# Second top-k: two tiles searched by bits on ScalarE instead of one, ties on GpSimd

### What is the reference?

```python
qkv = src @ in_proj_w.T + in_proj_b                      # dense attention, 16 heads of 8
attn = softmax(q @ k.T / sqrt(8)); dense = (attn @ v) @ out_proj_w.T + out_proj_b
Q, K, V = src @ Qp_w.T + Qp_b, src @ Kp_w.T + Kp_b, src @ Vp_w.T + Vp_b
aw = softmax(Q @ K.T / 8)                                # 512 x 512
topv, topi = top_k(aw, 102)                              # of each row
sparse_attn = zeros.at[topi].set(topv)
sparse_attn = sparse_attn / (sum(sparse_attn) + 1e-9)
sparse = sparse_attn @ V
x = layernorm(src + sig * dense + (1 - sig) * sparse)
```

### What was edited?

Tile 0 joins tile 1 on ScalarE: 62 tests instead of 31, the two tiles alternating, so that each tile has its own column in the small tiles and GpSimd updates one while ScalarE tests the other. VectorE's best-of-eight search is left with tiles 2 and 3, in steps 2 to 39. Of the handling of equal values, marking them and adding them to the kept set moves from VectorE to GpSimd; counting and the running sum stay on VectorE, now for two tiles. The `keep` of tiles 2 and 3 moves ahead of the output product of the dense attention, and so do the turns of tiles 0 and 1, to the last step that has a turn; their products with V move behind the output product. The tests end at step 30 instead of 26.

```diff
--- before.py
+++ after.py
@@ -64,8 +64,8 @@
 TOP_PIECES = 2 * KEEP_ROUNDS
 
 EARLY, LATE = (0, 1), (2, 3)
-TOP_TILES = ((0,), LATE)
-BIT_TILE = 1
+TOP_TILES = LATE
...
-FIRST_TOP, LAST_TOP = 2, 36
-FIRST_TEST, LAST_TEST = 2, 27
-SPARSE_EARLY = 33
+FIRST_TOP, LAST_TOP = 2, 40
+FIRST_TEST, LAST_TEST = 2, 31
...
@@ -186,16 +185,18 @@
...
+        tied = [sb(f"tied{b}", [P, SEQ]) for b in BIT_TILES]
+        order = [sb(f"order{b}", [P, SEQ]) for b in BIT_TILES]
...
@@ -249,25 +246,23 @@
 
         def sparse_sides():
 
-            tops = [(h, n) for h in range(2) for n in range(TOP_PIECES)]
-            cost = [len(TOP_TILES[h]) for h, n in tops]
             out = {0: [("project_v", "B"), ("sparse_v", "B")], 1: [("sparse_scores", "B")]}
-            for n, arg in enumerate(tops):
-                step = FIRST_TOP + sum(cost[:n]) * (LAST_TOP - FIRST_TOP) // sum(cost)
-                out.setdefault(step, []).append(("top", arg))
-                if arg == (0, TOP_PIECES - 1):
-                    first_kept = step
+            for n in range(TOP_PIECES):
+                step = FIRST_TOP + n * (LAST_TOP - FIRST_TOP) // TOP_PIECES
+                out.setdefault(step, []).append(("top", n))
             for n in range(TESTS):
-                step = FIRST_TEST + n * (LAST_TEST - FIRST_TEST) // TESTS
-                out.setdefault(step, []).append(("test", n))
-                out.setdefault(step, []).append(("level", n))
-            for n, name in enumerate(("least", "ties", "last_kept")):
-                out.setdefault(LAST_TEST + 1 + n, []).append((name, 0))
-            out.setdefault(first_kept, []).append(("sparse_keep", (0,)))
-            out.setdefault(LAST_TEST + 4, []).append(("sparse_keep", (1,)))
-            for i in EARLY:
-                out.setdefault(SPARSE_EARLY + 2 * i, []).append(("sparse_turn", i))
-                out.setdefault(SPARSE_EARLY + 2 * i + 1, []).append(("sparse_out", i))
+                for b in BIT_TILES:
+                    step = FIRST_TEST + (2 * n + b) * (LAST_TEST - FIRST_TEST) // (2 * TESTS)
+                    out.setdefault(step, []).append(("test", (n, b)))
+                    out.setdefault(step, []).append(("level", (n, b)))
+            for b in BIT_TILES:
+                for n, name in enumerate(("least", "ties", "last_kept")):
+                    out.setdefault(LAST_TEST + 2 * n + b, []).append((name, b))
+                out.setdefault(LAST_TEST + 6 + b, []).append(("sparse_keep", (b,)))
+            last = max(TURN_AT)
+            out.setdefault(last, []).extend(("sparse_turn", i) for i in EARLY)
+            out.setdefault(last, []).append(("sparse_keep", LATE))
+            out.setdefault(last + 2, []).extend(("sparse_out", i) for i in EARLY)
             out.setdefault(max(TURN_AT) + 1, []).append(("project_out", "B"))
             return out
 
@@ -306,7 +301,6 @@
                     piece("sparse_qk", k)
                 attention(k, core, piece)
                 if k == "B":
-                    piece("sparse_keep", LATE)
                     piece("early_out", k)
                     for name in ("sparse_turn", "sparse_out"):
                         for i in LATE:
...
@@ -352,38 +346,57 @@
             for g in range(G):
                 pool.memset(mpad[g][:, :, :], 0.0).then_inc(sem("mpad_zero"), 1)
 
-            pool.memset(cand[:, :], START).then_inc(sem("cand_ready"), 1)
+            pool.memset(cand[:, :], START).then_inc(sem("cand_ready"), 2)
             level_steps = Steps(pool, "level_steps")
             level_steps.did(pool.memset(unit[:, :], START))
 
-            def update_level(n):
+            def update_level(n, b):
 
                 def did(ins):
                     level_steps.did(ins)
                     level_steps.wait()
 
-                pool.wait_ge(sem("test_done"), n + 1)
+                col = slice(b, b + 1)
+                pool.wait_ge(sem("test_done"), 2 * n + b + 1)
...
+                        pool.tensor_scalar(floor[:, col], level[:, col], normal[:, col], None, ALU.mult
                                            ).then_inc(sem("floor_ready"), 1)
+
+            def mark_ties(b):
+
+                pool.wait_ge(sem("least_ready"), b + 1)
+                pool.tensor_scalar(tied[b][:, :], E[:, BIT_TILES[b], :], least[:, b:b + 1], None, ALU.is_equal
+                                   ).then_inc(sem("tied_ready"), 1)
+
+            pool_ties = Steps(pool, "pool_ties")
+
+            def keep_ties(b):
+
+                pool.wait_ge(sem("ordered"), b + 1)
+                pool_ties.did(pool.tensor_scalar(order[b][:, :], order[b][:, :], ties_left[:, b:b + 1], None, ALU.is_le))
+                pool_ties.wait()
+                pool_ties.did(pool.tensor_tensor(order[b][:, :], order[b][:, :], tied[b][:, :], ALU.mult))
+                pool_ties.wait()
+                pool.tensor_tensor(W[:, BIT_TILES[b], :], W[:, BIT_TILES[b], :], order[b][:, :], ALU.add
+                                   ).then_inc(sem("last_kept"), 1)
 
             def setup():
 
...
+                    update_level(*k)
+                elif name == "least":
+                    mark_ties(k)
+                elif name == "last_kept":
+                    keep_ties(k)
                 elif name == "turn" and k in ("F1", "F2"):
...
@@ -710,9 +727,10 @@
                 elif name == "test":
 
                     act.wait_ge(sem("sp_exp"), T)
-                    act.wait_ge(sem("cand_ready"), k + 1)
-                    act.activation(junk[:, 0, :], E[:, BIT_TILE, :], ACT.Sign, bias=cand[:, 0:1], scale=-LIFT,
-                                   accum_out=signs[:, 0:1]).then_inc(sem("test_done"), 1)
+                    n, b = k
+                    act.wait_ge(sem("cand_ready"), 2 * n + b + 1)
+                    act.activation(junk[:, b, :], E[:, BIT_TILES[b], :], ACT.Sign, bias=cand[:, b:b + 1], scale=-LIFT,
+                                   accum_out=signs[:, b:b + 1]).then_inc(sem("test_done"), 1)
                 elif name == "sparse_turn":
                     act.wait_ge(sem("sp_T"), k + 1)
                     act.activation(ET[:, k, :, :], wide[k].rearrange("p (t q) -> p t q", t=T), ACT.Copy
@@ -818,39 +836,37 @@
                     dve.wait_ge(sem("w_in"), DMA * W_DMAS)
                     own_masks()
 
-            half_steps = [Steps(dve, f"sparse_steps{h}") for h in range(2)]
-
-            def top(h, n):
+            top_steps = Steps(dve, "top_steps")
+
+            def top(n):
 
                 round_, replace = divmod(n, 2)
                 whole, left = round_ < KEEP // 8, KEEP % 8
-                steps = half_steps[h]
                 from_ = W if round_ else E
-                tiles = TOP_TILES[h]
                 if n == 0:
-                    dve.wait_ge(sem("sp_exp"), TOP_TILES[h][-1] + 1)
+                    dve.wait_ge(sem("sp_exp"), T)
                 else:
-                    steps.wait()
+                    top_steps.wait()
                 if not whole and replace:
-                    steps.did(dve.memset(top8[:, tiles[0]:tiles[-1] + 1, left:8], -1.0))
-                    steps.wait()
+                    top_steps.did(dve.memset(top8[:, TOP_TILES[0]:TOP_TILES[-1] + 1, left:8], -1.0))
+                    top_steps.wait()
+                for i in TOP_TILES:
+                    if replace:
+                        top_steps.did(dve.match_replace(W[:, i, :], top8[:, i, :], from_[:, i, :], -1.0))
+                    else:
+                        top_steps.did(dve.max(top8[:, i, :], from_[:, i, :]))
+
+            scale_steps = Steps(dve, "scale_steps")
+
+            def keep(tiles):
+
+                if tiles == LATE:
+                    top_steps.wait()
+                else:
+                    dve.wait_ge(sem("last_kept"), tiles[0] + 1)
                 for i in tiles:
-                    if replace:
-                        steps.did(dve.match_replace(W[:, i, :], top8[:, i, :], from_[:, i, :], -1.0))
-                    else:
-                        steps.did(dve.max(top8[:, i, :], from_[:, i, :]))
-
-            scale_steps = Steps(dve, "scale_steps")
-
-            def keep(tiles):
-
-                if tiles == (BIT_TILE,):
-                    dve.wait_ge(sem("last_kept"), 1)
...
@@ -863,32 +879,27 @@
 
             tie_steps = Steps(dve, "tie_steps")
 
-            def least_kept():
-
-                dve.wait_ge(sem("floor_ready"), 1)
-                tie_steps.did(dve.scalar_tensor_tensor(W[:, BIT_TILE, :], E[:, BIT_TILE, :], floor[:, 0:1], E[:, BIT_TILE, :],
+            def least_kept(b):
+
+                i = BIT_TILES[b]
+                dve.wait_ge(sem("floor_ready"), b + 1)
+                tie_steps.did(dve.scalar_tensor_tensor(W[:, i, :], E[:, i, :], floor[:, b:b + 1], E[:, i, :],
                                                        ALU.is_lt, ALU.max))
                 tie_steps.wait()
-                tie_steps.did(dve.tensor_reduce(least[:, :], W[:, BIT_TILE, :], AX.X, ALU.min))
-
```

(102 more changed lines are left out.)

### What did one profiled run look like?

How to read it: one execution, slowest core, us unless ns; L and a number is a source line. 1 busy time by engine, 2 the same in 40 slices (tenths; PEclk the granted TensorE clock), 3 DMA queues, 4 the chain that set the end, 5 groups by cost and what they waited for, 6 DMA issues and landing times.

```text
span 277.0 us, 4502 instructions; the slowest of 8 cores (274.4 to 277.0 us)
## 1 busy us (share of the span) xinstructions
PE 238.3 (86%) x1732; PEld 141.0 (51%) x1732; DVE 192.8 (70%) x421; ACT 128.2 (46%) x257; POOL 42.1 (15%) x118
## 2 busy tenths in 40 slices
PE   7779999999988999995989976786864799799994
PEld 2338666766644546351555544445432555455653
DVE  5496677677420466489999999999999940352745
ACT  2404566566561060526666957775533226114014
POOL 4100004000000203001333342432200000010130
PEclk9986999999995999997555979997997559999999
DMA  6800000000000000000000000000000000000000
GB/s 138 251 1 2 0 2 1 2 4 0 2 0 0 2 0 0 2 0 1 0 1 2 1 0 2 0 2 0 4 0 0 0 2 1 0 2 0 1 0 21
DMA packets 1638, 3.13 MB, mean 11 GB/s; under 512 B 336, under 2 KB 1232, under 8 KB 1616
## 3 DMA queue, kind: packets, MB, share of 16 engines
q1 hardware_dynamic: 1616, 2.83, 4.0%
HBM read 2.70 MB, written 0.13 MB: 10 GB/s over the span
## 4 chain that ended last, share of the span: by engine, by line
PE 52%; DVE 38%; ACT 3%; issue 3%; POOL 1%; DMA 1%; DVEq 0%
DVE mpad L813 12%; PE low L490 11%; PE sbank L466 9%; DVE W L839 9%; PE pv L524 8%; DVE top L841 8%; PE low L434 3%; PE sbank L434 3%; PE low L639 3%; PE low L441 2%; PE sbank L597 2%; PE low L561 1%; PE pv L510 1%; PE sbank L627 1%; PE low L446 1%
## 5 line engine op out<-in xcount | busy, mean ns | idle before, releaser
L665 ACT ACTIVATE pT<-low 128x512 f32<-128x512 f32 x128 | 70.1, 593 | 59.3 <-PE low L490 58.5
L490 PE MATMUL low<-qp,kx 32*128 32x256 f32 x512 | 95.1, 458 | 0.5 <-ACT pT L665 0.5
L466 PE MATMUL sbank<-kx,qm 32*128 32x512 f32 x256 | 82.2, 741 | 14.5 <-DVE mpad L813 13.5
L813 DVE TENSOR_REDUCE mpad<-sbank 128x2 f32<-128x1024 f32 x64 | 77.4, 1218 | 18.7 <-PE sbank L466 18.5
L490 PEld LDWEIGHTS low<-qp,kx 32*128 32x128 f32 x512 | 63.3, 214 | 9.5 <-ACT pT L665 3.0
L466 PEld LDWEIGHTS sbank<-kx,qm 32*128 32x128 f32 x256 | 24.3, 209 | 37.8 <-DVE mpad L813 23.4
L524 PE MATMUL pv<-pT,vp 128*32 128x256 f32 x512 | 38.0, 423 | 1.2 <-DVE ctxt L790 1.2
L714 ACT ACTIVATE junk<-E,cand 128x512 bf16<-128x512 f32 x31 | 22.3, 721 | 11.7 <-POOL cand L382 6.1
L434 PE MATMUL sbank<-warm 128*128 128x512 bf16 x100 | 25.1, 403 | 1.4 <-POOL warm L346 1.4
L524 PEld LDWEIGHTS pv<-pT,vp 128*32 128x32 f32 x512 | 14.5, 116 | 19.3 <-issue 12.6
L839 DVE MATCH_REPLACE8 W<-top,W 128x512 f32<-128x512 f32 x36 | 24.2, 676 | 0.0
(11 more groups left out here) (188 smaller groups left out, 251.0 us busy)
## 6 DMA issues: line engine op xcount, KB each, us to landing
w_B<-in_B SPq DMA_DIRECT2D x1, 896.0 KB, 10.4
row_pack<-in_rows SPq DMA_DIRECT2D x1, 704.0 KB, 8.1
w_A<-in_A SPq DMA_DIRECT2D x1, 576.0 KB, 9.6
x<-in_x SPq DMA_DIRECT2D x1, 256.0 KB, 2.9
w_first<-in_first SPq DMA_DIRECT2D x1, 206.0 KB, 2.9
out<-x_out SPq DMA_DIRECT2D x2, 64.0 KB, 1.7
colp<-in_colp SPq DMA_DIRECT2D x1, 0.5 KB, 10.7
own_at<-in_own_at SPq DMA_DIRECT2D x1, 1.0 KB, 11.1
```

Source lines behind the costliest of these rows:

```text
L466: last = pe.matmul(sbank[n % 2][:, c, :], qm[g][lines, tokens], kx[K_OF[g]][lines, :], start=True, stop=True)
L490: last = pe.matmul(low[:, item % ST_BANKS, kt % 2 * HALF:(kt % 2 + 1) * HALF], kx[K_OF[g]][lines, kt * P:(kt + 1) * P], qp[u % 2][lines, : ...
L665: act.activation(pT[u % 2][:, j, 2 * a:2 * a + 2, :], low[:, n % ST_BANKS, :].rearrange("p (k q) -> p k q", q=HALF), ACT.Exp, scale=SCALE) ...
L813: dve.tensor_reduce(lines[:, p % 2 * 2:p % 2 * 2 + 2, ONES_AT[g]], sbank[step % 2][:, :, :], AX.X, ALU.max, negate=True).then_inc(sem("max ...
```

### How long did it take before?

| | before |
|---|---|
| time, median of 3 | 278.97 us (277.99 to 279.76) |
| profiled execution | 278.69 us, span of the slowest core 277.0 us |
| spans of the 8 cores | 274.4 to 277.0 us |
| granted TensorE clock, mean | 0.889 to 0.900 |
| busy, share of the span | PE 86%, VectorE 70%, ScalarE 46%, GpSimd 15% |

### What was predicted before the run?

The prediction took VectorE as the second round's limit before the change and ScalarE after it. The last context 8 us earlier and 3 us given back in the tail made -5 us: 274.5 us, range 269 to 281 us.

### What happened to the run time?

The kernel now needs 1.5% less time.

| | before | after |
|---|---|---|
| time, median | 279.37 us (277.99 to 279.80, 4 runs) | 275.01 us (274.18 to 276.04, 4 runs) |
| ratio, 95% interval | | 0.9848 (0.9819 to 0.9878) |
| profiled execution, span of the slowest core | 278.69 us, 277.0 us | 276.04 us, 274.2 us |
| spans of the 8 cores | 274.4 to 277.0 us | 268.8 to 274.2 us |
| granted TensorE clock, mean of a core | 0.889 to 0.900 | 0.876 to 0.905 |

A fourth run of the kernel before, 279.80 us, came with the result.

A forecast was written before the change was run, and what follows sets the result against it.

The forecast's parts named there:

- VectorE is the limit: Second attention round: VectorE nearly always busy from 122 to about 219 us; taking tile 0 off it removes 17.7 us.
- ScalarE becomes the limit: Second round: 31 added ScalarE tests make a step 2.8 to 2.95 us over steps 6 to 30; last test near 211 us.
- the sum: From 128.7 us: 71 us of steps, 9 us first tests, 2 us oT copies, then about 19 us of VectorE work.
- ScalarE's step: Steps 6 to 30: 2.14 tests of 0.81 us and a pair of exponentials of 1.0 to 1.2 us, 2.8 to 2.95 us.
- VectorE's 19 us behind the last test: Tie work of two tiles, keeps and last pieces: last context at nearly 229 us against 237.4 us, 8 us gained.
- The tail gives back 2.5 to 3 us: Between last context and layer norm: products of tiles 0 and 1 (2.05 us) and their turns add 2.5 to 3 us.
- The earlier keep of the late tiles is hidden: In the tail: it only hides what was already nearly hidden behind the warming products.
- The rival: ScalarE's in-order queue: tests waiting for GpSimd hold back exponentials and PE, 0.2 us for each of 62, 12 us; ends at 285 us.

### Why was the prediction right?

The main cause: VectorE set the pace of the second round, and the search of one tile was taken off it. With that search left out of the kernel before and nothing put in its place, the time fell from 279.57 to 268.91 us, by 10.7 us. The change itself gained 4.4 us, since it pays for the search on ScalarE and in the drain. The round is the stretch from the first row maximum of the sparse scores to the last of the attention, the drain goes from there to the last context, and the tail from there to the first statistics of the layer norm.

- *VectorE is the limit, and 17.7 us of it are removed.* Right. It waited for nothing from the second row maximum on, and afterwards waited 16.6 us for PE in the same stretch.
- *ScalarE becomes the limit, at 2.8 to 2.95 us a step, and the last test ends near 211 us.* Right in kind, and not for the whole round: cutting half of the tests to 8 columns took 6.2 us off the changed kernel (275.01 to 268.82 us), cutting all of them 10.4 us (264.63 us). The size was off: the last test ended at 207.4 us, on a core that began the round 1.4 us later than the one the sum was made for, and the steps took 2.67 us ((207.96 - 127.92) / 30 between row maxima) against 2.94 us before. The term that was mis-sized is ScalarE's step: a test beside another costs 0.70 us and not 0.81 us. The last row maximum came 8.3 us sooner than before, measured from the start of the round, and not 7.
- *PE's own work is in no term of the sum.* That was not safe: from 180 to 210 us PE was busy 28.2 of 30 us on core 0, at a clock of 0.79, and ScalarE only 25.2, so there PE at its granted clock was nearer to the limit. Core 5 was granted 0.94 there and its round took 79.3 us, against 82.8 to 83.1 us on the other seven.
- *VectorE's 19 us behind the last test give the last context near 229 us, 8 us sooner.* This step failed. Its own terms add up to 229.7 us (128.7 for the start, 71 for the steps, 9 and 2 for the first tests and the copies, 19), 7.7 us sooner than 237.4. The context came at 232.9 us (core 4), and the drain grew from 22.2 to 24.7 us. VectorE's work did not have to fill it: VectorE was busy 20.3 of the 24.7 us. PE waited 0.7 and 1.5 us behind two contexts that stood behind VectorE's side work, and then ran at 0.50 until 231 us; over the drain its clock was 0.65, against about 0.72 before. With the tie pieces left out, PE ran at 1.00 there on three cores and at about 0.9 on the others, the drain was 17.8 to 18.5 us and the time 268.08 us. That the two waits brought the low clock is not shown. GpSimd had no part in it: with its tie pieces back on VectorE the drain was 24.67 us and the time 275.55 us.
- *The tail gives back 2.5 to 3 us.* Right in kind, too large: 10.88 against 9.11 us, 1.8 us. The products of tiles 0 and 1 occupy PE for 1.95 us between the warming products and the late turns; their own turns were out of the way before the last context was read.
- *The earlier keep of the late tiles is hidden.* Right: that part alone in the kernel before took 279.50 us against 279.57 us.
- *The rival: tests waiting for GpSimd hold back the queue, 0.2 us each, 12 us.* It did not happen. ScalarE idled 2.4 us for it in all 62 tests, since the other tile's test or an exponential ran meanwhile. One tile alone had idled 11.7 us in its 31 tests before.

That 274.5 us came so close to 275.01 us is in part luck, since two errors partly cancel: the last context came 5.8 us sooner instead of 8 (91.2 + 22.2 against 82.9 + 24.7 us), and the tail gave back 1.8 us instead of 3, which leaves -4.0 us against a forecast of -5.

The Trainium skill has nearly the same price for a test: ScalarE: Activation LUTs, section "What ACT_TABLE_LOAD costs", puts an activation with a bias read from a column at about 280 ns and 0.833 ns for each column, an estimate of 706 ns for 512 columns and 287 ns for 8. The traces agree, with 720 and 298 ns.

### What carries over to other kernels?

Work moved off the full engine onto one with idle time is worth what the second engine's idle time can take: here 17.7 us left VectorE, 31 more tests with their accumulator reads entered ScalarE (half of 44.4 + 12.0 us, or 28 us busy), and round and drain together shortened by 5.8 us. Two searches of one kind ran better in turn than one alone, since each hid the other's wait (2.4 us idle in 62 tests, against 11.7 us in 31). Where VectorE's queue holds both long side work and the small steps that PE waits for, try the side work behind the small step, which no run here did: waits of 0.7 and 1.5 us stood ahead of 15 us of PE at half clock, and leaving the tie pieces out took the ratio to the kernel before from 0.985 to 0.962, about 6.4 us.

### What did the runs show of the hardware?

**Short waits of PE can be followed by a long stretch at half clock.** After idling 0.7 and 1.5 us behind contexts, PE was busy 13.72 of the 15 us from 216 to 231 at 0.50; with the tie pieces and those two waits gone it was busy 12.07 of 15 us at 1.00 on core 1, on the same kinds of products. The length of a wait does not tell the length of the stretch behind it. With tile 0's tests cut to 8 columns, core 1 waited 0.6 and 0.8 us for the same two contexts and was then granted 0.50 from 206 to 222 us; core 0 waited 0.6 and 1.5 us and was granted 0.50 from 206 to 212 us, 1.00 from 213 to 215 and 0.50 again from 216 to 219. Nor does a busy PE keep the full clock: in the changed kernel core 0 was granted 0.50 from 190 to 195 us while PE was busy 5.00 of 5 us, and its waits from 176 to 200 us were 1.8 us in all, the longest 1.0 us. Why the cores of one run differ (0.94 on core 5 from 180 to 210 us, 0.77 to 0.82 on the other seven) stays open: their programs are the same but for the rows they keep, and no run here controls it. Without ties the rounds split likewise: 82.9 and 83.0 us on two cores, 79.4 to 80.8 us on six.

**VectorE and GpSimd slow each other.** The two running sums of the changed kernel (L901, both inputs in SBUF), on VectorE:

```profile
216.41 1.22 DVE L901 TENSOR_TENSOR_SCAN order<-tied 128x512 f32<-128x512 f32 x1
219.69 2.05 DVE L901 TENSOR_TENSOR_SCAN order<-tied 128x512 f32<-128x512 f32 x1
```

and GpSimd's pieces beside the second:

```profile
219.39 1.27 POOL L396 TENSOR_TENSOR order<-order,tied 128x512 f32<-128x512 f32 x1
220.74 2.06 POOL L398 TENSOR_TENSOR W<-W,order 128x512 f32<-128x512 f32 x1
...
225.78 1.26 POOL L398 TENSOR_TENSOR W<-W,order 128x512 f32<-128x512 f32 x1
```

The second sum took 2.05 us and the addition that overlaps it (220.74) 2.06 us, against 1.22 and 1.26 us for the others; GpSimd's product at 219.39, which also overlaps that sum, took 1.27 us, as long as the other one. With the ties all on VectorE both sums took 1.22 us. It cost no time here, since the drain was 24.67 us either way. By the Trainium skill, SBUF — State Buffer, section "Who interferes with whom", a VectorE instruction with two inputs in SBUF contends with a GpSimd instruction that reads SBUF. The second sum agrees with that; the first, at 216.41, was not lengthened although GpSimd's piece of 215.25 (1.57 us) was still running for its first 0.4 us.
